# Experts' results sent to their tokens' rows and added by eight plain transfers; the experts' first product in full fp32

## The chip, the cores and the metric

The kernel runs on one core of one Trainium2 chip. The metric is the device time of one execution in microseconds (us), the median of several runs. The engines are named as the profile names them: PE (TensorE, the matmuls), PEld (its weight loads), DVE (VectorE), ACT (ScalarE), POOL (GpSimd), SP (SyncE, which here only issues transfers). A name with a q, such as SPq, is the engine's own queue of instructions.

## The reference

One transformer layer over x of shape (4, 1024, 128), all fp32. `xn` is the layer norm of x. The result is `x + attention(xn) + ffn(xn)`.

The attention has 8 heads and low-rank projections (32 columns): scores over 128 + 32 dimensions, softmax over all 1024 keys, the values from the same 32-column latent, and an output product.

The ffn is a mixture of 8 experts with the best 2 taken for each token:

```python
logits = xf @ gate_w                                   # 4096 tokens x 8 experts
top_w, top_idx = jax.lax.top_k(logits, TOP_K)          # 2 of 8
top_w = jax.nn.softmax(top_w)
h = gelu(einsum('td,edf->tef', xf, w1) + b1)           # 128 -> 512
y = einsum('tef,efd->ted', h, w2) + b2                 # 512 -> 128
out = einsum('ted,te->td', y, combine)                 # weights of the chosen two
```

## The kernel before

**Attention.** Heads are taken four at a time (`GROUP`), queries 512 at a time (`QC`). This makes 16 blocks (`NBLOCKS`) of 16 units (`BLOCK`), 256 units in all; a unit is one tile of 128 keys for two of the four heads. Every engine runs a loop `slot(u)` over the units in program order. In a unit PE makes the scores (lines 1141 and 1142, two matmuls in fp32r each for two heads), ACT takes their exponentials into a ring of 8 tiles (`probs`, line 626), and PE multiplies those by the values (line 1155). PE also makes, 22 units ahead, a product whose row maxima DVE takes (lines 1178 and 969). POOL adds the exponentials of five of the eight key tiles of a block into `psum` (`add_probs`, line 462: 10 adds in a block), so that PE has to sum only the rest (`sums_of`, line 1101). ACT may write a place of the ring again only when POOL has added what stood there. PE's small products between (queries, biases, sums, outputs) use one PSUM bank, `aux`, in an order worked out by `aux_in_slot`. The sums of block b are made in the fourth unit of block b + 1; those of block 7 are made on entering the experts' stage.

**Routing.** During units 0 to 19 DVE chooses the experts, counts, and gives each of the 8192 (token, choice) pairs a slot among 39 tiles of 256 slots, all slots of a tile belonging to one expert. From unit 28 on, `dispatch` on POOL sends the normalised rows with their weight as a 129th column to these slots in HBM: 64 indirect transfers of 128 rows (line 478), two of every three units. ACT fetches the rows it sends ahead of that (`load_stage`).

**Experts.** After unit 127 (`EXPERTS_AT` = 128) all engines turn to the 39 tiles. For tile i PE transposes the slots (`slots_in`, line 1204), forms the hidden layer (`hidden`, line 1213), its product with w2 (`output`, line 1223) and transposes the result back (`slots_out`, line 1232). The order on PE in a tile is slots_in(i+1), output(i), hidden(i+1), slots_out(i). DVE splits w1 and the slots into a high and a low fp32r part (lines 885 to 897), so that `hidden` is three fp32r matmuls for each of four column groups; ACT applies gelu (line 579); DVE adds the bias (`yT`, line 904) and multiplies by the token's weight (`y_out`, line 912); POOL stores the tile with one plain transfer (line 485). SP issues for each tile, in this order, the slots xg(i), w1(i+1), w2(i) and the biases (lines 344, 338, 352, 355); the loads that go by the tile's expert read its number from SBUF first. The slots of a tile may be loaded when `y_out` of the tile three earlier is written.

**Second half.** Then units 128 to 255 follow, as before. During them POOL gathers the experts' rows back, token by token, with an indirect transfer that adds in flight (`fetch`, line 496): 64 of them, each of 128 rows, spread from unit 130 to unit 232 at 13/8 units apart. The last 22 units (234 to 255) have no maxima left to make.

The lines that carry the order on POOL and on PE at the turn:

```python
for j in range(len(FETCHES)):
    if fetch_unit(j) == u:
        fetch(j)
...
add_context(EXPERTS_AT - 1)
fill(("sums", EXPERTS_AT // BLOCK - 1, 0))
pe.wait_ge(max_done, EXPERTS_AT + LEAD)
pe.wait_ge(aux_read, AUX_BEFORE["sums", EXPERTS_AT // BLOCK - 1, 0] + 1)
slots_in(0)
hidden(0)
```

Of the kernel before, what the change touches and what calls it, by code (L numbers as in the profile page):

```python
# [4 lines left out]
FP32 = mybir.dt.float32  # L5
# [7 lines left out]
P = 128  # L13
# [3 lines left out]
QC = 512  # L17
# [25 lines left out]
ROW = D + 1  # L43
DISPATCH_AT = 28
FETCHING = 4
# [3 lines left out]
C_COLS = {"bo": D, "upper": P, "ones": P, "falling": E, "tile_no": NTILES}  # L49
# [51 lines left out]
def added(b):  # L101

    return ADDED if b < NBLOCKS - 1 else ADDED - 2
# [10 lines left out]
FETCH_ORDER = [t for b in (2, 3, 0, 1) for t in range(b * KT, (b + 1) * KT)]  # L114
FETCHES = [(n - 2 * k, k) for n in range(NT + 2) for k in range(TOPK) if 0 <= n - 2 * k < NT]


def fetch_unit(j):

    return EXPERTS_AT + 2 + j * 13 // 8  # L120

# [5 lines left out]
def moe_transformer_layer(nc, x, up, weights, wo, consts, w1, w2, b12, out):  # L127
    with ExitStack() as ctx:
# [7 lines left out]
        xT_st = sb("xT_st", [P, 2, QC])  # L136
# [32 lines left out]
        first_w = sb("first_w", [P, 2, NT])  # L169
# [4 lines left out]
        ys_dram = nc.dram_tensor("y_sorted", (NTILES * SLOTS, D), FP32).ap()  # L174
# [9 lines left out]
        w2_t = xT_st  # L184
        xg = sb("xg", [P, 3, 2, ROW])
        b12_t = sb("b12_t", [P, 2, FT + 1])
# [19 lines left out]
        w1_hl = sb("w1_hl", [P, 2, 2, F], FP32R)  # L206
        xgT = sb("xgT", [P, 2, 2, SLOTS], FP32R)
        h_t = sb("h_t", [P, 2, FT * SLOTS])
        sb("unused", [P, 2 * QC * 2])
        y_out = sb("y_out", [P, 2, 2, D])  # L210
        yT = sb("yT", [P, SLOTS])

# [41 lines left out]
        rows_fetched = [sem(f"rows_fetched{i}") for i in range(FETCHING)]  # L254
# [4 lines left out]
        w2_in = [sem(f"w2_loaded{i}") for i in range(2)]  # L259
        b_in = [sem(f"expert_biases_loaded{i}") for i in range(2)]  # L260
        xgT_ready = sem("xgT_ready")
        xgT_copied = sem("xgT_copied")
        xgT_high = sem("xgT_high")
        w1_high = sem("w1_high")
        w1_split = sem("w1_split")
# [6 lines left out]
        y_stored = [sem(f"y_stored{i}") for i in range(2)]  # L272
# [34 lines left out]
        def _(sp):  # L307
# [27 lines left out]
            def load_w1(i):  # L335
                if i >= 2:
                    sp.wait_ge(w1_split, i - 1)
# [3 lines left out]
            def load_tile(i):  # L341
# [5 lines left out]
                if i < NTILES - 1:  # L347
                    load_w1(i + 1)
                e = expert(i)
                if i >= 2:  # L350
                    sp.wait_ge(yT_copied, i - 1)
# [41 lines left out]
            for b in range(-1, EXPERTS_AT // BLOCK):  # L393
                in_block(b)
# [959 lines left out]
```

## Time and profile before

| what | value |
|---|---|
| median of 3 runs | 887.4 us (886.64 to 888.25) |
| the profiled execution | 884.57 us |
| its span, first to last instruction | 882.7 us |
| PE, POOL, DVE, ACT busy | 92%, 69%, 61%, 46% of the span |
| mean granted TensorE clock | 0.957 of full speed |

The span is what the profile's times count in; the execution's own time has 1.87 us around it. Busy shares are means over stages with different limits, so they don't say which engine sets the end in a stage. The stages by the trace: start and routing up to about 135 us, attention of the first half up to 389, experts 389 to 551, attention of the second half up to 883.

### The profile page before, as it was taken

To read this page: it belongs to the slowest core of one execution; us is meant where nothing else is said; L and a number is where in the kernel's file an instruction comes from. 1 tells how busy PE (TensorE), PEld (TensorE's weight loads), DVE (VectorE), ACT (ScalarE), POOL (GpSimd) and SP (SyncE) were. 2 spreads that over 40 slices of the span, in tenths; PEclk is the share of its full clock that TensorE was granted. 3 is DMA by queue.
4 is the path that set the end of the run, shared out by engine and by line. 5 is a ranking of instruction groups with operands and counts; after the bars stand their busy time and mean duration, and the time that the engine had idled before them with its cause. 6 is when DMAs were issued, how large, how long until landed. Compare 5 with 4: busy or idle time off the path is not lost.

```text
span 882.7 us, 12626 instructions
## 1 busy us (share of the span) xinstructions
PE 814.8 (92%) x4324; PEld 495.0 (56%) x4324; DVE 536.3 (61%) x841; ACT 405.1 (46%) x605; POOL 609.2 (69%) x367
## 2 busy tenths in 40 slices
PE   6787989999999999968999999999898989998896
PEld 5444445455545545536999998555453535453443
DVE  5889696565656656545777776665464646563102
ACT  4442444555555555533444444554454535453442
POOL 2460827699999999991111112799999999999990
PEclk9887999999999999988999999999999989998888
DMA  9920000111111111115777775012111111111211
GB/s 240 186 75 1 1 0 10 41 51 38 52 41 49 51 43 44 44 32 171 211 212 214 216 215 156 14 28 32 15 29 16 30 19 26 22 23 22 49 51 34
DMA packets 95990, 61.92 MB, mean 70 GB/s; under 512 B 16439, under 2 KB 86455, under 8 KB 95895
## 3 DMA queue, kind: packets, MB, share of 16 engines
q1 hardware_dynamic: 74088, 43.39, 19.7%
q0 software_dynamic: 13136, 13.54, 6.9%
q10 hardware_dynamic: 8704, 4.20, 1.7%
q8 instruction: 35, 0.57, 0.3%
q14 instruction: 27, 0.22, 0.1%
HBM read 41.77 MB, written 18.81 MB: 69 GB/s over the span
## 4 chain that ended last, share of the span: by engine, by line
PE 54%; POOL 29%; DVE 7%; issue 5%; DMA 2%; ACT 2%; SPq 1%; POOLq 0%; DVEq 0%; ACTq 0%
POOL psum L462 19%; POOL acc L496 10%; PE ps L1141 9%; PE ps L1178 8%; PE ps L1155 8%; PE ps L1142 7%; PE ps L1223 6%; PE ps L1213 5%; PE ps L1101 4%; DVE mcol L969 3%; DMA xg<-x_sorted 1%; PE ps L1204 1%; PE ps L1035 1%; PE ps L1067 1%; ACT probs L626 1%
## 5 line engine op out<-in xcount | busy, mean ns | idle before, releaser
L969 DVE TENSOR_REDUCE mcol<-ps 128x1 f32<-128x1024 f32 x256 | 313.1, 1224 | 227.6 <-PE ps L1178 227.0
L626 ACT ACTIVATE probs<-ps 128x1024 f32<-128x1024 f32 x256 | 260.4, 1024 | 287.3 <-PE ps L1142 250.2
L462 POOL TENSOR_TENSOR psum<-psum,probs 128x1024 f32<-128x1024 f32 x124 | 313.9, 2641 | 2.5 <-ACT probs L626 1.7
L1141 PE MATMUL ps<-q_hh,k_lh 128*128 128x512 f32 x512 | 220.7, 431 | 0.7 <-DVE y_out L912 0.7
L1142 PE MATMUL ps<-q_l,k_h 67*128 67x512 f32 x512 | 205.3, 401 | 0.0
L1178 PE MATMUL ps<-k_lh,q_hh 128*128 128x512 f32 x512 | 171.1, 417 | 17.4 <-DVE mcol L969 14.1
L1141 PEld LDWEIGHTS ps<-q_hh,k_lh 128*128 128x128 f32 x512 | 97.8, 191 | 139.4 <-ACT probs L626 89.7
L1155 PE MATMUL ps<-probs,ckv 128*32 128x512 f32 x1024 | 138.4, 613 | 8.1 <-ACT probs L626 8.1
L462 POOL TENSOR_TENSOR psum<-probs 128x1024 f32<-128x1024 f32 x32 | 82.2, 2635 | 68.1 <-ACT probs L626 37.3
L1178 PEld LDWEIGHTS ps<-k_lh,q_hh 128*128 128x128 f32 x512 | 84.5, 195 | 66.4 <-issue 59.8
L485 POOL DMA_DIRECT2D y_sorted<-y_out x39 | 27.9, 715 | 127.9 <-DVE y_out L912 123.3
L496 POOL DMA_INDIRECT acc<-y_sorted,slot_of x64 | 99.2, 1550 | 12.3 <-issue 6.7
L1142 PEld LDWEIGHTS ps<-q_l,k_h 67*128 67x128 f32 x512 | 98.4, 192 | 15.8
L579 ACT ACTIVATE h_t<-ps,b_t 128x256 f32<-128x256 f32 x156 | 61.3, 476 | 82.1 <-DMA b_t<-b 45.3
L1223 PE MATMUL ps<-h_t,xT_st 128*128 128x256 f32 x312 | 74.9, 383 | 0.1
L478 POOL DMA_INDIRECT x_sorted<-stage,slot_of x64 | 62.7, 980 | 12.8 <-issue 6.4
L1213 PE MATMUL ps<-xgT,w_hl 128*128 128x256 f32 x468 | 69.7, 299 | 1.1 <-DVE xgT L887 1.1
L1213 PEld LDWEIGHTS ps<-xgT,w_hl 128*128 128x128 f32 x468 | 61.5, 191 | 3.2 <-DVE w_hl L897 1.3
L1223 PEld LDWEIGHTS ps<-h_t,xT_st 128*128 128x128 f32 x312 | 56.9, 192 | 6.9 <-issue 0.4
L1155 PEld LDWEIGHTS ps<-probs,ckv 128*32 128x32 f32 x1024 | 20.3, 108 | 55.1 <-issue 41.5
L927 DVE TENSOR_TENSOR q_l<-ps,q_hh 64x512 fp32r<-64x512 f32 x64 | 43.0, 672 | 2.1 <-ACT q_hh L584 2.1
L584 ACT ACTIVATE q_hh<-ps 128x512 fp32r<-128x512 f32 x64 | 37.9, 592 | 12.2 <-PE ps L1067 12.1
(142 smaller groups left out, 600.3 us busy)
## 6 DMA issues: line engine op xcount, KB each, us to landing
w_t<-w SPq DMA_DIRECT2D x39, 256.0 KB, 3.1
xT_st<-w SPq DMA_DIRECT2D x39, 256.0 KB, 3.2
x_sorted<-zero_row SPq DMA_DIRECT2D x1, 5031.0 KB, 34.8
xg<-x_sorted SPq DMA_DIRECT2D x39, 129.0 KB, 2.7
y_sorted<-y_out POOLq DMA_DIRECT2D x39, 128.0 KB, 2.9
stage<-x_normalised ACTq DMA_DIRECT2D x32, 128.0 KB, 2.1
packed_w<-reciprocals SPq DMA_DIRECT2D x15, 256.0 KB
acc<-x SPq DMA_DIRECT2D x4, 512.0 KB, 6.7
```

Source lines behind the costliest of these rows:

```text
L462: pool.tensor_tensor(psum[:, pair, :], before, probs[:, u % PROBS, :], ALU.add).then_inc(pool_added, 1)
L478: pool.indirect_dma_start(out=xs_dram, out_offset=bass.IndirectOffsetOnAxis(ap=slot_of[:, k, t:t + 1], axis=0), in_=stage[:, t % STAGED, k ...
L496: pool.indirect_dma_start(out=acc[:, t, :], out_offset=None, in_=ys_dram, in_offset=bass.IndirectOffsetOnAxis(ap=slot_of[:, k, t:t + 1], a ...
L579: act.activation(h_t[:, i % 2, f * SLOTS:(f + 1) * SLOTS], ps[:, f * 512:f * 512 + SLOTS], ACT.Gelu, bias=b12_t[:, i % 2, f:f + 1]).then_i ...
L626: act.activation(probs[:, u % PROBS, :], sc[u % 2], ACT.Exp, scale=SCALE).then_inc(probs_ready, 1)
L969: dve.reduce_max(mcol[:, m // BLOCK % 2, m % BLOCK:m % BLOCK + 1], sc[1] if early_max(m) else mx, AX.X).then_inc(max_done, 1)
L1141: pe.matmul(sc[u % 2][:, here], k_lh[:, at:at + P], q_hh[:, q, :], start=True, stop=False)
L1142: last = pe.matmul(sc[u % 2][:, here], k_h1[0:QS, at:at + P], q_l1[0:QS, q, :], start=False, stop=True)
L1155: last = pe.matmul(cx[h * DC:(h + 1) * DC, :], ckv[:, block_of(b)[0] * KT + kt, :], probs[:, (u - 1 + h // 2) % PROBS, h % 2 * QC:(h % 2 + ...
L1178: last = pe.matmul(place[:, c * QC:(c + 1) * QC], q_hh[:, q, tile], k_lh[:, at + c * QC:at + (c + 1) * QC], start=True, stop=True)
L1213: last = pe.matmul(ps[:, f * 512:f * 512 + SLOTS], w1_hl[:, i % 2, w, f * P:(f + 1) * P], xgT[:, i % 2, v, :], start=(w == v), stop=(w == 1))
L1223: last = pe.matmul(mx[:, 512:512 + SLOTS], w2_t[:, i % 2, f * P:(f + 1) * P], h_t[:, i % 2, f * SLOTS:(f + 1) * SLOTS], start=(f == 0), st ...
```

## The change

The experts' results no longer go to HBM in slot order to be gathered by 64 indirect transfers. Each slot carries, in a 130th column, the row at which its result belongs (choice, then partition, then tile; unused slots carry a large number and are turned to rows that nobody reads). In the experts' stage POOL sends each half tile to these rows with an indirect transfer, two for each tile. In the second half eight plain transfers with an add, 512 KB each, add the rows onto `acc`.

`hidden` becomes one fp32 matmul for each column group, on w1 as it is loaded; the splits by DVE go. The first slots are dispatched at unit 24 in place of 28. POOL adds three key tiles in place of five in block 7 (`added`), and PE sums the other two. On PE slots_in(0) comes ahead of the sums of block 7 and hidden(0) right behind them, without the wait for their reading; the table of gelu is loaded ahead on ACT; the scores of unit 128 come between the last output and the last slots_out. w2 and the biases come as one packed transfer into three buffers, and SP's order is w1(i), xg(i), w2(i). xg has its rows in another order, two adjacent ones for each partition.

```diff
-DISPATCH_AT = 28
+DISPATCH_AT = 24
+NOWHERE = TOPK * NTOK
...
-    return ADDED if b < NBLOCKS - 1 else ADDED - 2
+    return ADDED - 2 if b in (EXPERTS_AT // BLOCK - 1, NBLOCKS - 1) else ADDED
...
+FETCH_AT = {EXPERTS_AT + 2: (2, 0), EXPERTS_AT + 6: (3, 0), EXPERTS_AT + 14: (2, 1), EXPERTS_AT + 18: (3, 1),
+            EXPERTS_AT + 40: (0, 0), EXPERTS_AT + 46: (1, 0), EXPERTS_AT + 56: (0, 1), EXPERTS_AT + 62: (1, 1)}
...
             def load_w1(i):
                 if i >= 2:
-                    sp.wait_ge(w1_split, i - 1)
+                    sp.wait_ge(hidden_ready, (i - 1) * FT)
...
+            def load_w2(i):
+
+                if i >= 3:
+                    sp.wait_ge(yT_copied, i - 2)
+                sp.dma_start(w2_t[:, i % 3, :], w2[bass.ds(expert(i), 1), :, :].rearrange("a p d -> p (a d)"))\
+                    .then_inc(w2_in[i % 3], 16)
+
+            def load_slots(i):
                 if i >= 3:
                     sp.wait_ge(y_copied, i - 2)
                 sp.dma_start(xg[:, i % 3, :, :],
-                             xs_dram[i * SLOTS:(i + 1) * SLOTS, :].rearrange("(a p) d -> p a d", p=P))\
+                             xs_dram[i * SLOTS:(i + 1) * SLOTS, :].rearrange("(p a) d -> p a d", a=2))\
                     .then_inc(x_in[i % 3], 16)
...
+            sp.wait_ge(routed, 1)
+            load_w1(0)
+            load_w2(0)
+            load_w1(1)
             for i in range(STAGED):
                 sp.wait_ge(rows_sent[i], NT * TOPK // STAGED * 16)
+            load_slots(0)
+            load_slots(1)
+            load_w2(1)
+            for i in range(2, NTILES):
+                load_w1(i)
+                load_slots(i)
+                load_w2(i)
...
-            def store_tiles():
+            def send_tiles():
+
                 for i in range(NTILES):
                     pool.wait_ge(y_copied, i + 1)
-                    pool.dma_start(ys_dram[i * SLOTS:(i + 1) * SLOTS, :].rearrange("(a p) d -> p a d", p=P),
-                                   y_out[:, i % 2, :, :]).then_inc(y_stored[i % 2], 16)
+                    for a in range(2):
+                        pool.indirect_dma_start(
+                            out=y_dram, out_offset=bass.IndirectOffsetOnAxis(ap=dst_of[:, i % 4, a:a + 1], axis=0),
+                            in_=y_out[:, i % 4, a, :], in_offset=None).then_inc(y_stored[i % 4], 16)
...
+            def fetch(b, k):
+
+                if k > 0:
+                    pool.wait_ge(rows_fetched[b], k * 16)
+                elif b < 2:
+                    pool.wait_ge(aux_read, AUX_BEFORE["out", EXPERTS_AT // BLOCK - 1, 0] + 1)
+                rows = y_dram[k * NTOK:(k + 1) * NTOK, :].rearrange("(p t) d -> p t d", t=NT)
+                here = slice(b * KT, (b + 1) * KT)
+                pool.dma_start(acc[:, here, :], rows[:, here, :], accum_op=ALU.add).then_inc(rows_fetched[b], 16)
...
             for u in range(-LEAD, EXPERTS_AT):
                 slot(u)
+            act.activation(spare[:, 1:2], spare[:, 0:1], ACT.Gelu)
...
             def slots_transposed(i):
                 dve.wait_ge(xgT_ready, i + 1)
+                if i >= 2:
+                    dve.wait_ge(hidden_ready, (i - 1) * FT)
+                dve.tensor_copy(xgT[:, i % 2, :], mx[:, 0:SLOTS]).then_inc(xgT_copied, 1)
...
+                if i >= 4:
+                    dve.wait_ge(y_stored[i % 4], i // 4 * 32)
+                dve.tensor_tensor(dst_of[:, i % 4, :], xg[:, i % 3, :, ROW - 1], C["nowhere"][:, 2 * i:2 * i + 2], ALU.min)
...
             def hidden(i):
 
-                pe.wait_ge(w1_split, i + 1)
+                pe.wait_ge(w1_in[i % 2], (i // 2) * 16 + 16)
                 pe.wait_ge(xgT_copied, i + 1)
                 for f in range(FT):
-                    for w, v in ((0, 0), (0, 1), (1, 0)):
-                        last = pe.matmul(ps[:, f * 512:f * 512 + SLOTS], w1_hl[:, i % 2, w, f * P:(f + 1) * P],
-                                         xgT[:, i % 2, v, :], start=(w == v), stop=(w == 1))
-                    last.then_inc(hidden_ready, 1)
+                    pe.matmul(ps[:, f * 512:f * 512 + SLOTS], w1_t[:, i % 2, f * P:(f + 1) * P], xgT[:, i % 2, :],
+                              start=True, stop=True).then_inc(hidden_ready, 1)
...
             def experts():
 
                 add_context(EXPERTS_AT - 1)
+                pe.wait_ge(max_done, EXPERTS_AT + LEAD)
+                slots_in(0)
                 fill(("sums", EXPERTS_AT // BLOCK - 1, 0))
-                pe.wait_ge(max_done, EXPERTS_AT + LEAD)
+                hidden(0)
                 pe.wait_ge(aux_read, AUX_BEFORE["sums", EXPERTS_AT // BLOCK - 1, 0] + 1)
-                slots_in(0)
-                hidden(0)
...
                     if not last:
                         hidden(i + 1)
+                    else:
+                        scores(EXPERTS_AT, 0)
+                        scores(EXPERTS_AT, 1)
                     slots_out(i)
```

## Rows read from the trace of the kernel before

**Rows 1.** Busy time by stretch: engines with counts, granted clock, DMA share, GB/s.

```profile
core 0: us, PE busy (x) PEld busy (x) DVE busy (x) ACT busy (x) POOL busy (x), PEclk, DMA share, GB/s
134.75:357.83 223.08, 223.07 (x1184) 120.48 (x1188) 138.37 (x143) 118.88 (x168) 201.81 (x119) 1.00 0.14 42
...
388.94:405.20 16.26, 8.24 (x41) 3.50 (x41) 2.97 (x7) 3.07 (x5) 7.02 (x5) 0.64 0.32 93
405.20:547.37 142.17, 140.48 (x910) 128.97 (x911) 108.07 (x262) 60.09 (x154) 26.48 (x37) 0.99 0.72 207
547.37:594.10 46.73, 44.48 (x219) 25.62 (x217) 29.20 (x33) 24.20 (x30) 36.32 (x19) 1.00 0.11 21
594.10:844.20 250.10, 230.73 (x1165) 121.69 (x1164) 123.91 (x125) 115.12 (x134) 239.12 (x124) 0.94 0.16 25
844.20:882.70 38.50, 30.77 (x193) 15.04 (x192) 6.66 (x9) 13.61 (x14) 16.41 (x8) 0.94 0.17 49
```

**Rows 2.** Waits from 594 to 844 us: us in total, times, longest.

```profile
ACT probs L626 <- POOL psum L462: 37.1, 19, 3.1
```

**Rows 3.** Instruction groups of the whole span: count, busy us, mean ns, idle before.

```profile
L496 POOL DMA_INDIRECT acc<-y_sorted,slot_of x64 | 99.2, 1550 | 12.3 <-issue 6.7 <-POOL psum L462 5.6
L478 POOL DMA_INDIRECT x_sorted<-stage,slot_of x64 | 62.7, 980 | 12.8 <-issue 6.4 <-POOL psum L462 5.5 <-ACT stage L612 0.5
L485 POOL DMA_DIRECT2D y_sorted<-y_out x39 | 27.9, 715 | 127.9 <-DVE y_out L912 123.3 <-issue 4.6
```

**Rows 4.** POOL in order of time, blocks 7 and 9: start, us, instruction, idle before.

```profile
364.28 4.75 POOL L462 TENSOR_TENSOR psum<-probs 128x1024 f32<-128x1024 f32 x2
...
603.29 1.54 POOL L496 DMA_INDIRECT acc<-y_sorted,slot_of  x1 [0.16 <-POOL psum L462]
...
607.41 1.54 POOL L496 DMA_INDIRECT acc<-y_sorted,slot_of  x1 [0.16 <-POOL psum L462]
```

**Rows 5.** The chain around the turn to the experts: start, us, what.

```profile
357.83 2.71 PE ps L1101 x24
388.94 6.12 issue
395.06 5.36 PE ps L1101 x24
...
405.20 2.87 PE ps L1223 x8
```

**Rows 6.** Transfers of the whole span: count, KB each, us from issue to landing.

```profile
x_sorted<-stage,slot_of POOLq DMA_INDIRECT x64, 2.3
...
packed_c<-consts SPq DMA_DIRECT2D x1, 215.5 KB, 7.5
```

**Rows 7.** The chain within one tile of the experts' stage: start, us, what.

```profile
451.51 1.73 PE ps L1223 x8
453.24 1.43 PE ps L1213 x12
455.11 1.73 PE ps L1223 x8
```

**Rows 8.** Two tiles in order of time, and how xg's loads land in the stage.

```profile
443.50 0.61 DVE L912 TENSOR_SCALAR y_out<-ps,xg 128x128 f32<-128x128 f32 x2
444.14 0.38 SPq L344 DMA_DIRECT2D xg<-x_sorted  x1
447.48 0.44 PE L1204 MATMUL ps<-packed_w,xg 128*128 128x128 f32 x2 [0.41 <-DMA xg<-x_sorted]
DMA to landing us min/median/max: 2.1/2.7/3.5
```

**Rows 9.** PE's first scores after the experts, in order of time.

```profile
550.98 0.50 PE L1141 MATMUL ps<-q_hh,k_lh 128*128 128x512 f32 x1 [0.70 <-DVE y_out L912]
```

**Rows 10.** Two adjacent 512-column matmuls of PE in the last block.

```profile
852.96 0.40 PE L1141 MATMUL ps<-q_hh,k_lh 128*128 128x512 f32 x1
853.20 0.40 PE L1142 MATMUL ps<-q_l,k_h 67*128 67x512 f32 x1
```

More of the change, by code:

```diff
@@ L253, in moe_transformer_layer @@
         rows_sent = [sem(f"rows_sent{i}") for i in range(STAGED)]
-        rows_fetched = [sem(f"rows_fetched{i}") for i in range(FETCHING)]
+        rows_fetched = [sem(f"rows_fetched{i}") for i in range(B)]
         weighted = sem("weighted")
@@ L271, in moe_transformer_layer @@
         y_copied = sem("y_copied")
-        y_stored = [sem(f"y_stored{i}") for i in range(2)]
+        y_stored = [sem(f"y_stored{i}") for i in range(4)]
         scores_ready = sem("scores_ready")
@@ L408, in _ @@
                     store(2 * KT, 3 * KT)
-            for i in range(FETCHING):
-                sp.wait_ge(rows_fetched[i], NT // FETCHING * TOPK * 16)
+            for b in range(2):
+                sp.wait_ge(rows_fetched[b], TOPK * 16)
             store(0, 2 * KT)
@@ L511, in _ @@
                     dispatch(at // 3 * TOPK + at % 3)
-                for j in range(len(FETCHES)):
-                    if fetch_unit(j) == u:
-                        fetch(j)
+                if u in FETCH_AT:
+                    fetch(*FETCH_AT[u])
         @block.scalar
@@ L611, in load_stage @@
                     .then_inc(staged[t % STAGED], 16)
-                act.activation(here[:, :, D], first_w[:, :, t], ACT.Copy).then_inc(weighted, 1)
+                act.activation(here[:, :, D:ROW], tags[:, :, t, :], ACT.Copy).then_inc(weighted, 1)
             def exponentials(u):
                 act.wait_ge(scores_ready, u + 1)
-                if u == EXPERTS_AT + PROBS - 1:
-                    for i in range(2):
-                        act.wait_ge(y_stored[i], (NTILES + 1 - i) // 2 * 16)
+                if u == EXPERTS_AT + PARTED:
+                    for i in range(4):
+                        act.wait_ge(y_stored[i], (NTILES + 3 - i) // 4 * 32)
                 if u >= PROBS:
@@ L946, in add_out @@
                 if batch >= 2:
-                    for i in range(FETCHING):
-                        dve.wait_ge(rows_fetched[i], (batch - 1) * KT // FETCHING * TOPK * 16)
+                    dve.wait_ge(rows_fetched[batch], TOPK * 16)
                 first = batch * KT + c * (KT // 2)
@@ L1090, in add_sums @@
                 pe.wait_ge(probs_ready, (b + 1) * BLOCK)
-                for kt in range(ADDED - 1, KT):
-                    last = sums_of(b, kt, aux, kt == ADDED - 1, kt == KT - 1)
+                for kt in range(added(b) - 1, KT):
+                    last = sums_of(b, kt, aux, kt == added(b) - 1, kt == KT - 1)
                 last.then_inc(sums_ready, 1)
```

118 lines of the change are left out of this document (39 added, 79 removed).

## The prediction, made before the changed kernel ran

> **What bounds the kernel now.** I read the busy time by stretch first, because the kernel changes its limit from stage to stage, then who waits for whom in each stretch, then the order of time where a stretch shows idle time. I cut the stretches at the sums of a block, so that two of them hold the same six blocks of work: 134.75 to 357.83 in the first half, 594.10 to 844.20 in the second.
>
> In the first of these PE is busy 223.07 of 223.08 us at full clock: PE is the bound, 37.2 us a block. In the second the six blocks take 250.10 us, PE is busy 230.73 of them at a mean granted clock of 0.94 (so part of even this is at the lower of the two levels, 1.2 and 2.4 GHz), and POOL is busy 239.12 [rows 1]. The waits agree: ACT waits 37.1 us for POOL's adds, 19 times [rows 2]. What POOL has there, and does not have to that amount in the first half, are the 64 gathers that add, 1550 ns each [rows 3]. From one gather to the next with one add between them it is 607.41 - 603.29 = 4.12 us; an add by itself takes 4.75 / 2 = 2.37, so a gather costs POOL 1.75 us with its gap [rows 4]. A block has 10 adds (23.7), 9.8 gathers (17.2) and one product of 1.3: 42.2 us, against 37.2 for PE. So POOL is the bound of the second half.
>
> In the experts' stage PE is busy 140.48 of 142.17 us [rows 1]. A tile repeats every 3.60 us, of which 1.73 is `output` (8 fp32 instructions), 1.43 `hidden` (12 fp32r ones) and 0.44 the transposes [rows 7]. The stage's mean is 142.17 / 38 = 3.74, so 0.14 a tile is waiting, mostly for xg. At the turn into the stage PE stands still for 6.12 us and then makes the sums of block 7 in 5.36 us, which took 2.71 at full clock in block 6 [rows 5]; the granted clock of this stretch is 0.64 [rows 1].
>
> **The change, part by part.**
>
> *The 64 gathers go, 8 plain transfers come.* POOL's work in a block falls to 25 us, and PE's 37.2 sets the pace. Of the six blocks in the second half, units 234 to 243 have no maxima (two matmuls each) and four queries are missing, against the first half: 24 matmuls at 0.24 us [rows 10], 5.7 us. The six blocks then take 223.1 - 5.7 = 217.4 in place of 250.1: **-32.7 us**. The tail from 844.20 on is already paced by PE and the last products, with POOL at 16.41 of 38.50 [rows 1]: no change. What an adding plain transfer costs POOL the trace does not show. Below: a plain store of 256 rows, 0.72 us. Above: 1024 rows of 512 bytes at the adding gather's price for 128, 8 x 1.55 = 12.4 us [rows 3]. A plain store's price for each row, 0.715 / 256, times 1024 gives 2.9; I take 2.9, as it too is a plain transfer. Four stand in block 8, 11.6 us together, and POOL has 37.2 - 25 = 12 us to spare in a block and a ring of 8 units beside it: hidden, 0. Without this cover it would be 8 x 2.9 = 23 us. The rows are needed some 30 units later, so their landing matters little.
>
> The Trainium skill, "DMA: Bandwidth & Descriptors", section "Why a DMA increments its semaphore by 16 and not by 1", says that one descriptor moves one contiguous run of the last dimension; the last dimension here is 128 elements, so by that rule a transfer has 1024 descriptors if nothing joins them. If POOL pays for each as for a row of an adding gather, this is the upper bound, which is a rival below.
>
> *The scatters in the experts' stage.* POOL issues two indirect transfers a tile in place of one plain store: 2 x (0.98 + 0.2) = 2.4 us (12.8 us of gaps over 64), or 2 x (1.55 + 0.2) = 3.5 [rows 3] if they cost as much as the adding ones. Both are under the tile's period of 3.9, and `y_out` has four buffers: 0. POOL has nothing else there.
>
> *`hidden` in fp32.* It has the shape of `output`, 4 fp32 matmuls of 128x256, so 1.73 in place of 1.43: the tile's least period is 3.90. The DVE splits that go were beside PE. The wait for xg shrinks: its load is issued when `y_out` is written (443.50 + 0.61, issue 444.14); PE comes to the transposes at 447.48 - 0.41 = 447.07, 2.9 us later, and the load lands in 2.7 us (2.1 to 3.5) [rows 8]. With a tile 0.3 longer there are 3.2 us for it. It has half as many rows, but w1 now goes just ahead of it. I take 0.02 for the wait, 3.92 in all: 38 x 3.92 = 149.0 in place of 142.2, **+6.8 us**. Bounds: no wait at all, 148.2 (+6.0); every load landing in 3.5, 3.90 + 0.3 = 4.20, 159.6 (+17.4).
>
> *The turn.* Before: from 388.9 to the first `output` at 405.2 [rows 5]. After, POOL is not waited for: its add of unit 114 began at 364.28 [rows 4]; with dispatch 4 units earlier four transfers of 1.15 are left among the adds of units 114 to 119, the last behind the fifth: 364.3 + 5 x 2.37 + 4 x 1.15 = 380.8. The last rows land 2.3 later [rows 6] and xg(0) 2.7 after that with 0.4 for its issue, at 386.2, some 2.7 us ahead of 388.9; the loads of w1 and w2 go earlier. PE then runs slots_in 0.44, sums with 40 instructions in place of 24, 2.71 x 40 / 24 = 4.5 at full clock, hidden(0) 1.73, slots_in(1) 0.2: 6.9 us, so the first `output` starts at 395.8 in place of 405.2. **-9.4 us**; gelu's table is loaded beside the sums. The two more key tiles that PE sums (1.8 us) are in this. If the clock stayed low it would be 5 us less. Queued behind PE's new wait for xg(0) are the sums, and behind those ACT's `sums_sb`; if xg(0) is late, they all are.
>
> *The end of the stage.* The scores of unit 128 fill the waits for `yT` and `y_out`, of which the latter is 0.70 [rows 9]: **-0.7**, between 0 and -0.9.
>
> *The start.* The constants grow from 215.5 KB by 72.7 KB ahead of two loads of x [rows 6], one small memset on POOL and one DVE copy in routing come: between 0 and +1, I take **+0.4**. POOL's dispatching 4 units earlier puts 3 to 4 transfers, 4 us, into block 1; POOL was busy 201.81 of 223.08 us in these six blocks, 21 us idle [rows 1], which covers it, and later blocks carry the same load as before: 0 (4 us if the idle time lies elsewhere). SP's loads ahead of the wait for the rows: 0, its queue holds nothing else then.
>
> Sum: -32.7 + 6.8 - 9.4 - 0.7 + 0.4 = **-35.6 us**. The profiled execution's own time was 884.57, so 849.0; the median of the runs shown is 2.8 above it, so 851.8, say **852 us**.
>
> **Rivals.**
>
> *xg comes late.* For it: 0.72 DMA share in the stage, w1's 256 KB issued within a microsecond ahead of xg, and a load that is already waited for in places [rows 1, 8]. Against: xg and w2 have fewer, longer rows, and 0.3 us more time. At 3.5 to 3.6 us a load the tile takes 4.20 to 4.30, 0.28 to 0.38 over my 3.92, times 38: **863 to 866**. The same place would be hit if the first xg is late by some us.
>
> *An adding plain transfer costs POOL 12.4 us.* POOL then has 99 us more, four of them in block 8: 50 us against 12 us to spare and some 12 us of ring, so about 25 us are paid there, and 5 to 10 in blocks 10 and 11: **875 to 887**. Against: the plain store has 256 rows in 0.72 us [rows 3].
>
> *The scatters bound the experts' stage (slower).* One mechanism: POOL's time for two scatters a tile. It decides from the point where it eats the 35.6 us, 0.94 a tile, a period of 4.86, that is 2.2 us for a scatter beside its gap of 0.2. At 2.7 us the period is 5.8 and the stage 220 us in place of 149: **923**. For it: indirect transfers are the dearest on POOL, and these write HBM while four other streams run. Against: the dispatch's were 0.98 with the same 128 rows [rows 3].
>
> *The gap at the turn stays*, as xg(0) or POOL is late: the -9.4 becomes -3, **858**. For it: a margin of 2.7 us worked out from many steps.
>
> **How the numbers follow.** Forecast 0.72 (847 to 858), xg late 0.11, adding transfer 0.06, turn 0.06, scatters 0.05 (of which 0.01 stays below the crossing and is faster still). The likeliest gives 852. The forecast's own range is 847 to 858 from the bounds of wait, turn and start; to leave out no more than 2 in 10 I take 846 to 866, which takes in the turn and part of the late xg. What a measurement of this kernel tells from no change is 0.2%, 1.8 us: faster 0.94, same 0.02, slower 0.04.
>
> **What the profile after would show.** Right: no wait of ACT's exponentials for POOL in the second half, a mean clock near 1.00 there, six blocks in 217 to 219 us; tiles 3.90 to 3.95 us apart, POOL busy about two thirds of the stage; the sums of block 7 begun within 1 us of the last product of unit 127, at full clock. Wrong: PE idle before line 1204 for xg, POOL rows of the adding transfers above 5 us, scatters above 1.6 us, or a wait of PE for the rows at the turn.

## The result and the profile after

The changed kernel takes 859.6 us (858.2 to 863.3, 4 runs), the kernel before on the same chip 887.8 (886.6 to 893.1, 4 runs): a ratio of 0.968, 95% interval 0.964 to 0.972, 28.2 us less. 852 was predicted, within 846 to 866.

The profiled execution took 863.25 us with a span of 861.4, the slowest of its four. The same kernel was profiled once more (after_again below): 859.79 us with a span of 858.0. I use both, because the first has 5 us in the start that the second has not. The profiled execution of before, 884.57, is 3.3 us under this median of before, so differences of profiles come out smaller than the 28.2. The busy time of the first by stretch (engines with counts, granted clock, DMA share, GB/s), cut at the same events as before:

```profile
core 0: us, PE busy (x) PEld busy (x) DVE busy (x) ACT busy (x) POOL busy (x), PEclk, DMA share, GB/s
140.00:363.70 223.70, 223.66 (x1181) 120.79 (x1180) 138.30 (x143) 119.12 (x170) 205.37 (x122) 1.00 0.15 44
...
395.27:401.84 6.57, 6.57 (x52) 3.08 (x52) 0.42 (x1) 3.00 (x8) 0.00 (x0) 1.00 0.00 0
401.84:556.32 154.48, 150.63 (x760) 129.84 (x759) 56.92 (x188) 64.11 (x153) 70.88 (x74) 1.00 0.67 191
556.32:603.60 47.28, 45.62 (x217) 26.81 (x216) 29.29 (x34) 24.01 (x29) 31.27 (x18) 0.96 0.25 46
603.60:823.30 219.70, 219.12 (x1166) 117.84 (x1165) 123.84 (x125) 114.30 (x134) 153.09 (x71) 1.00 0.12 24
```

Against [rows 1] the six blocks of the second half go from 250.10 to 219.70 us, PE is busy in 219.12 of them at full clock, and POOL's busy time falls from 239.12 to 153.09: the bound has moved from POOL to PE. ACT's exponentials wait for POOL once in these blocks (us, times, longest), where it was 19 times [rows 2]:

```profile
ACT probs L627 <- POOL psum L462: 2.4, 1, 2.4
```

The stretch before the first `output` has the clock at 1.00 where it was 0.64. In the experts' stage PE is idle for 3.85 of 154.48 us, and the 38 steps from one tile to the next take 4.07 us each.

What POOL issues, as groups of the whole span (busy us, mean ns, idle before), and how the transfers land:

```profile
L487 POOL DMA_INDIRECT y_of_tokens<-y_out,dst_of x78 | 74.7, 958 | 97.5 <-DVE y_out L904 85.6 <-issue 11.9
L478 POOL DMA_INDIRECT x_sorted<-stage,slot_of x64 | 63.0, 984 | 12.8 <-issue 6.7 <-POOL psum L462 5.3 <-ACT stage L613 0.5
L501 POOL DMA_DIRECT2D acc<-y_of_tokens x8 | 7.4, 928 | 0.0
...
acc<-y_of_tokens POOLq DMA_DIRECT2D x8, 512.0 KB, 6.0
```

So 64 gathers of 1550 ns [rows 3] have become 8 transfers of 928 ns (683 to 1297), and a scatter costs what the dispatch's costs, 958 ns.

The whole difference, stage by stage, from the two profiles of the kernel after. "Sums" is PE's product for the sums of a block. The stage runs here from the start of the first to the start of the last instruction of `output`, 1.5 us more than the 38 steps from tile to tile.

| piece | before | after | after_again | predicted change | measured |
|---|---|---|---|---|---|
| start, to the sums of block 0 | 134.75 | 140.0 | 135.4 | +0.4 | +5.3, +0.7 |
| six blocks, first half | 223.1 | 223.7 | 223.7 | 0 | +0.6 |
| turn, to the first `output` | 47.4 | 38.1 | 38.0 | -9.4 | -9.2, -9.4 |
| experts' stage | 143.7 | 156.0 | 159.1 | +6.8 | +12.3, +15.4 |
| end of stage, to the sums of block 8 | 45.2 | 45.8 | 44.4 | -0.7 | +0.6, -0.8 |
| six blocks, second half | 250.1 | 219.7 | 219.7 | -32.7 | -30.4 |
| rest | 38.5 | 38.1 | 37.7 | 0 | -0.4, -0.8 |
| sum | 882.7 | 861.4 | 858.0 | -35.6 | -21.3, -24.7 |

**Where the missing part went.** The chain through one tile of the stage (start, us, what):

```profile
401.84 1.73 PE ps L1208 x8
403.57 1.74 PE ps L1199 x8
...
405.33 0.27 SPq L327
...
406.04 0.34 SPq L332
...
406.42 3.73 DMA xg<-x_sorted
...
410.20 0.44 PE ps L1191 x2
```

and the same place in order of time:

```profile
405.56 0.61 DVE L904 TENSOR_SCALAR y_out<-ps,xg 128x128 f32<-128x128 f32 x2 [1.39 <-PE ps L1217]
...
406.04 0.34 SPq L332 DMA_DIRECT2D w_t<-w  x1
...
406.42 0.43 SPq L345 DMA_DIRECT2D xg<-x_sorted  x1
...
410.20 0.44 PE L1191 MATMUL ps<-packed_w,xg 128*128 128x128 f32 x2 [0.73 <-DMA xg<-x_sorted]
```

`hidden` ends at 405.31. SP waits for that with its next w1, then reads the expert's number (line 327), and issues w1 at 406.04 and xg at 406.42. `y_out`, which frees the slots' buffer, is written at 405.56 + 0.61 = 406.17. xg needs both, and w1's place in the queue is the later of the two by 0.25 us. It lands at 410.15, 0.73 us after PE wanted it. In all 37 tiles xg is issued 0.38 to 0.40 us behind w1. The waits for xg in the stage (us, times, longest):

```profile
PEld ps L1191 <- DMA xg<-x_sorted: 6.4, 11, 1.0
PE ps L1191 <- DMA xg<-x_sorted: 3.4, 7, 0.8
```

PEld, which loads the weights of a matmul ahead of it, waits in 11 tiles; PE's seven waits are seen in tiles where PEld waits too, so they are the same waits and the two rows are not added. The recorded expectations count both rows (9.8 us in this profile); below I give PEld's alone.

The load itself did not get faster, though the stage now moves its bytes in well under half the packets: 18544 in the stage against 42646 before, at a DMA share of 0.67 against 0.72, and xg's median landing is 2.8 us against 2.7 [rows 8].

### The profile page after: what moved, and what is told of

The parts are those of the page before. It is cut to its first block, busy times and chain, and to the rows that moved or that the text cites. A ratio compares the mean times of both kernels' runs of the same rounds, so it can differ in the third digit from the quotient of the medians.

```text
span 861.4 us, 12085 instructions
## 1 busy us (share of the span) xinstructions
PE 817.8 (95%) x4184; PEld 495.1 (57%) x4184; DVE 485.0 (56%) x764; ACT 409.0 (47%) x606; POOL 553.9 (64%) x347
## 4 chain that ended last, share of the span: by engine, by line
PE 84%; DVE 8%; DMA 4%; ACT 2%; issue 1%; SPq 1%; DVEq 0%; ACTq 0%
PE ps L1128 16%; PE ps L1142 14%; PE ps L1165 14%; PE ps L1129 13%; PE ps L1208 6%; PE ps L1199 6%; PE ps L1088 5%; DVE mcol L958 3%; DMA xg<-x_sorted 3%; PE ps L1054 2%; PE ps L1095 1%; PE ps L1191 1%; ACT probs L627 1%; PE ps L1022 1%; PE ps L1217 1%
## 5 line engine op out<-in xcount | busy, mean ns | idle before, releaser
L627 ACT ACTIVATE probs<-ps 128x1024 f32<-128x1024 f32 x256 | 260.1, 1024 | 271.0 <-PE ps L1129 267.6
L462 POOL TENSOR_TENSOR psum<-psum,probs 128x1024 f32<-128x1024 f32 x120 | 285.4, 2434 | 5.8 <-ACT probs L627 4.9
L462 POOL TENSOR_TENSOR psum<-probs 128x1024 f32<-128x1024 f32 x32 | 78.0, 2448 | 142.3 <-PE ps L1088 103.2
L487 POOL DMA_INDIRECT y_of_tokens<-y_out,dst_of x78 | 74.7, 958 | 97.5 <-DVE y_out L904 85.6
L580 ACT ACTIVATE h_t<-ps,w_t 128x256 f32<-128x256 f32 x156 | 65.8, 472 | 90.4 <-PE ps L1199 90.4
L1199 PE MATMUL ps<-stage,w_t 128*128 128x256 f32 x312 | 73.8, 379 | 0.0
L1208 PE MATMUL ps<-h_t,w_t 128*128 128x256 f32 x312 | 73.8, 379 | 0.0
L478 POOL DMA_INDIRECT x_sorted<-stage,slot_of x64 | 63.0, 984 | 12.8 <-issue 6.7
L1199 PEld LDWEIGHTS ps<-stage,w_t 128*128 128x128 f32 x312 | 59.2, 190 | 8.8 <-issue 0.8
L1208 PEld LDWEIGHTS ps<-h_t,w_t 128*128 128x128 f32 x312 | 56.2, 190 | 6.0
L904 DVE TENSOR_SCALAR y_out<-ps,xg 128x128 f32<-128x128 f32 x78 | 23.8, 346 | 53.5 <-PE ps L1217 53.5
```

The costliest lines, as they stand in the source:

```text
L462: pool.tensor_tensor(psum[:, pair, :], before, probs[:, u % PROBS, :], ALU.add).then_inc(pool_added, 1)
L478: pool.indirect_dma_start(out=xs_dram, out_offset=bass.IndirectOffsetOnAxis(ap=slot_of[:, k, t:t + 1], axis=0), in_=stage[:, t % STAGED, k ...
L487: pool.indirect_dma_start(out=y_dram, out_offset=bass.IndirectOffsetOnAxis(ap=dst_of[:, i % 4, a:a + 1], axis=0), in_=y_out[:, i % 4, a, : ...
L580: act.activation(h_t[:, i % 2, f * SLOTS:(f + 1) * SLOTS], ps[:, f * 512:f * 512 + SLOTS], ACT.Gelu, bias=w2_t[:, i % 3, FT * D + f:FT * D ...
L627: act.activation(probs[:, u % PROBS, :], sc[u % 2], ACT.Exp, scale=SCALE).then_inc(probs_ready, 1)
L1199: pe.matmul(ps[:, f * 512:f * 512 + SLOTS], w1_t[:, i % 2, f * P:(f + 1) * P], xgT[:, i % 2, :], start=True, stop=True).then_inc(hidden_re ...
```

## The experiments

Two kinds of explanation stood for the stage's loss: xg is issued too late (SP's order, or the wait for its buffer), or it lands too late because others use the DMA engines beside it (the scatters, w1). For the gain, the question was which part belongs to the gathers and which to the turn. Medians of one group below were taken on the same chip, so they compare within the group; where a kernel was run once I compare stretches of its profile. How much such a stretch differs by itself can be read from the six profiles whose kernels have the change's own code in the experts' stage (after, after_again, and d1, t1, a2 and a1 below, of which d1 changes only the stores): their stages are 156.0, 159.1, 156.4, 156.0, 154.6 and 158.6 us.

### The loss in the experts' stage

**The changed kernel once more.** No edit.

> The changed kernel unaltered, for a second profile. The first one stood at 863.3 us while the other executions were 858.2 to 859.9. If the late start (sums of block 0 at 140.0 us against 134.8 before) belongs to the change, it is there again; if it belongs to that execution, the sums of block 0 come at 135 to 137 and the profiled time is about 859. The experts' stage should again take 154 us from the first to the last output product.

860.8 us (857.8 to 864.5, 4 runs), ratio 0.967 (0.962 to 0.971). The start is at 135.4. The stage is 159.1, or 157.6 in the expectation's measure, 3.6 us above the 154 expected, with PEld waiting 9.6 us for xg in 12 tiles.

**xg ahead of w1 on SP.**

```diff
-                load_w1(i)
                 load_slots(i)
+                load_w1(i)
                 load_w2(i)
```

> The changed kernel with xg(i) issued ahead of w1(i) on SP. Theory A (xg is late because w1's 256 KB go 0.4 us ahead of it): xg lands in 2.3 to 2.6 us instead of 2.8 (up to 3.8), PE's waits for xg (9.8 us by the profile) all but vanish, the stage takes 148 to 150 us in place of 154.5, the whole 4 to 6 us less. Theory B (xg is late because it may only be issued once y_out is written, whatever goes ahead of it): landing and stage within 1.5 us of the changed kernel. Theory C (fp32 hidden costs PE more than 0.3 us a tile): no change.

856.9 us, ratio 0.960 (0.955 to 0.964); stage 154.6, PEld's waits for xg 4.2 us in 7 tiles.

```profile
405.30 0.61 DVE L904 TENSOR_SCALAR y_out<-ps,xg 128x128 f32<-128x128 f32 x2 [1.40 <-PE ps L1217]
405.94 0.33 SPq L345 DMA_DIRECT2D xg<-x_sorted  x1
```

xg is now issued 0.03 us after `y_out` is written (405.30 + 0.61 = 405.91), where it was 0.25 after (406.17 and 406.42): one gate is gone, and the other opens only a quarter of a microsecond earlier. Most tiles are 3.89 us apart, with 0.3 to 0.8 more in about every sixth. The median is 3.9 us under that of the changed kernel on this chip, but the stage of 154.6 is no shorter than the shortest of the six above, and the start alone can differ by that much. So whether this edit by itself brings anything is not shown; the stage of 148 to 150 that was expected from it if w1's traffic were the cause did not come.

**A fourth buffer for xg**, SP's order as in the change.

```diff
-xg = sb("xg", [P, 3, 2, ROW])
+xg = sb("xg", [P, 4, 2, ROW])
...
-                if i >= 3:
-                    sp.wait_ge(y_copied, i - 2)
+                if i >= 4:
+                    sp.wait_ge(y_copied, i - 3)
```

> The changed kernel with four buffers for xg in place of three, so that each load may be issued a tile (3.9 us) earlier; order of transfers as in the changed kernel. Theories A and B: no wait for xg is left, stage 148 to 149 us, the whole 5 to 6 us less. Theory C: the stage stays at 154.

859.5 us, ratio 0.966 (0.962 to 0.970); stage 157.3 in place of the expected 149, PEld's waits 8.0 us in 14 tiles. I had taken the buffer for the gate. SP's issues in order of time show that it is not the one that counts:

```profile
442.26 0.34 SPq L332 DMA_DIRECT2D w_t<-w  x1
442.64 0.43 SPq L345 DMA_DIRECT2D xg<-x_sorted  x1
443.83 0.34 SPq L339 DMA_DIRECT2D w_t<-w  x1
446.34 0.34 SPq L332 DMA_DIRECT2D w_t<-w  x1
446.72 0.44 SPq L345 DMA_DIRECT2D xg<-x_sorted  x1
```

The buffer is free a tile earlier, but xg still leaves 0.38 us behind w1.

**Both edits together.**

> Both edits at once: four buffers for xg, and xg(i) ahead of w1(i) on SP, so that xg's issue waits neither for y_out of three tiles earlier nor for the hidden product two tiles earlier, which in the changed kernel and in the four-buffer one gates w1 and, behind it in SP's order, xg. Theory E (xg's issue is held by the order on SP, and its landing of 2.6 to 4.5 us then ends past PE's 3.9 us period): no wait of PE for xg is left but a rare one, stage 148 to 151 us, the whole 6 to 9 us under the changed kernel and 2 to 5 under xg first alone. If PE's waits come from something else than xg's issue, the stage stays at 153 or more.

> The four-buffer, xg-first version once more, beside the one with the split, so that the two are timed on the same chip in the same rounds: 852 to 855 us, every tile 3.89 us after the other, the sums of block 0 at 134 to 141 us.

853.9 us, ratio 0.960 (0.957 to 0.963), and in another group 852.6, ratio 0.958 (0.955 to 0.960). The stage is 149.2 us in both, outside the 154.6 to 159.1 of the six, and no wait for xg is left. By the ratios, from three chips, this is clear of the change (0.967) and not of xg first alone (0.960); it is the stage that separates them. SP's issues and PE's chain:

```profile
442.71 0.34 SPq L339 DMA_DIRECT2D w_t<-w  x1
443.09 0.44 SPq L345 DMA_DIRECT2D xg<-x_sorted  x1
445.59 0.34 SPq L332 DMA_DIRECT2D w_t<-w  x1
```

```profile
441.30 1.73 PE ps L1208 x8
443.03 1.73 PE ps L1199 x8
444.75 0.22 PE ps L1217 x2
444.97 0.22 PE ps L1191 x2
445.19 1.73 PE ps L1208 x8
```

xg now leaves 2.5 us ahead of the next w1, and a tile takes 3.89 us: 445.19 - 441.30. The median landing is 3.5 us in both, longer than the 2.8 of the kernel that waits for it. So the loss was not in how fast the load is but in when it is issued.

**Plain stores in place of the scatters** (each half tile goes to its slots' rows in order, so that the wrong tokens get the results).

```diff
-                        pool.indirect_dma_start(
-                            out=y_dram, out_offset=bass.IndirectOffsetOnAxis(ap=dst_of[:, i % 4, a:a + 1], axis=0),
-                            in_=y_out[:, i % 4, a, :], in_offset=None).then_inc(y_stored[i % 4], 16)
+                        at = i * SLOTS + a * P
+                        pool.dma_start(y_dram[at:at + P, :], y_out[:, i % 4, a, :]).then_inc(y_stored[i % 4], 16)
```

> The changed kernel with each indirect scatter replaced by a plain store of the same 128 rows to rows in slot order (so the experts' results are added to the wrong tokens). Theory D (the scatters to HBM delay xg's landing): landing max under 3.3, waits for xg under 3 us, stage 149 to 151. If not the scatters: waits for xg 6 to 15 us and stage 153 to 158 as in the changed kernel.

861.5 us in one run, stage 156.4, PEld's waits for xg 6.8 us in 8 tiles, xg landing in 2.8: as with the scatters. So it is not the scattering that delays the loads; that the same bytes are written beside them was not taken away.

**The kernel before with `hidden` as one fp32 matmul for each column group**, everything else as before (the splits still run, and the high part alone is multiplied, so the product is less exact).

```diff
-                    for w, v in ((0, 0), (0, 1), (1, 0)):
-                        last = pe.matmul(ps[:, f * 512:f * 512 + SLOTS], w1_hl[:, i % 2, w, f * P:(f + 1) * P],
-                                         xgT[:, i % 2, v, :], start=(w == v), stop=(w == 1))
+                    last = pe.matmul(ps[:, f * 512:f * 512 + SLOTS], w1_hl[:, i % 2, 0, f * P:(f + 1) * P].bitcast(FP32),
+                                     xgT[:, i % 2, 0, :].bitcast(FP32), start=True, stop=True)
```

> The kernel before with the experts' first product alone made in fp32, on the high parts that DVE still makes (the low parts are left out of the product, so the result is a little coarser). Everything else as before. By the prediction's price PE's period is 3.90 in place of 3.60 us a tile and the waits for xg shrink: stage 148.5 to 150 us in place of 142.2, the whole +6 to +8 us. If fp32 costs more than its instructions show, or the waits for xg stay, +11 to +13 us.

895.5 us against 891.4, ratio 1.005 (1.003 to 1.008). The stage is 152.0 in place of 143.7 (150.4 against 142.2 in the expectation's measure, which was 148.5 to 150), and PEld's waits for xg are 1.4 us in 4 tiles. This separates the two parts of the stage's loss. With the product in fp32 alone, in the old order of loads, the tiles are 3.89 apart and the waits nearly vanish, which is what the prediction had reasoned; the stage's +8.3 is near its +6.8. The rest, +4.0 to +7.1, is what the change's stage takes beyond this, and the two edits to its loads take it all away (149.2). The medians of this pair differ by less, 4.1 us, and +8.3 rests on one profile of the kernel before: the same kernel without its gathers, below, has the same code in this stage and takes 146.5 us in it, against which this run is +5.5.

### The gain in the second half and at the turn

**The kernel before without the 64 gathers** (the experts' results are left out of the output).

```diff
-                for j in range(len(FETCHES)):
-                    if fetch_unit(j) == u:
-                        fetch(j)
```

with the waits of DVE and SP for the gathered rows.

> The kernel before without its 64 adding gathers (the experts' results are left out of the output). By the prediction POOL then no longer bounds the second half: the six blocks take 217 to 220 us in place of 250.1, ACT waits for no add of POOL, and the execution is 851 to 855 us. If another engine or the exponentials' loop sets that pace, they stay above 230.

The six blocks of the second half in its one run:

```profile
602.50:821.70 219.20, 218.67 (x1165) 117.59 (x1164) 123.85 (x125) 114.38 (x134) 148.40 (x66) 1.00 0.04 12
```

The six blocks take 219.2 us with nothing else changed, 0.5 less than in the changed kernel. So the gathers account for all of the gain there. The eight adding transfers cost nothing that can be seen: the same 0.5 lies between the two kernels in the six blocks of the first half (223.2 and 223.7), where neither has such a transfer. The turn is 47.4 us as before. The whole took 862.8 us where 851 to 855 was expected: its start is 5.5 us later than in the profile of before (140.3) and its experts' stage 2.8 longer, in code that the edit does not touch.

**PE's old order at the turn** (sums, then the wait for the last maxima and for their reading, then slots_in(0) and hidden(0)), the rest as in the change.

> The changed kernel with PE's old order at the turn: sums, the wait for their reading, slots_in(0), hidden(0). Prediction's reading: POOL's lag was most of the gap, the order hides the reading of the sums and the copy of the slots, so from the sums of block 6 to the first output product 39.5 to 40.5 us in place of 38.0. If the order alone had made the gain at the turn: 44 or more.

From the sums of block 6 to the first `output` 39.6 us, against 38.0 (858.7 us in one run). PE's instructions there:

```profile
391.12 3.62 PE L1088 MATMUL ps<-probs,packed_c 128*32 128x512 f32 x32
395.50 0.41 PE L1191 MATMUL ps<-packed_w,xg 128*128 128x128 f32 x2 [0.76 <-issue]
396.52 1.97 PE L1199 MATMUL ps<-stage,w_t 128*128 128x256 f32 x8 [0.61 <-DVE stage L891]
```

The two idle times, 0.76 and 0.61, are what slots_in ahead of the sums covers.

**POOL adds all five key tiles of block 7.**

```diff
-    return ADDED - 2 if b in (EXPERTS_AT // BLOCK - 1, NBLOCKS - 1) else ADDED
+    return ADDED if b < NBLOCKS - 1 else ADDED - 2
```

> The changed kernel, but POOL adds five key tiles in block 7 as in all others, so that PE sums three in place of five. Prediction's reading (the gap at the turn was POOL's lag): PE waits 3 to 6 us for POOL again before these sums, less 1.8 us for its shorter sums, and the granted clock sinks there; from the sums of block 6 to the first output product 40 to 43 us in place of 38.0. If POOL's earlier dispatch alone had done it, no wait, and 36.2 us.

40.7 us against 38.0 (860.2 us in one run). PE saves 16 matmuls and stands still for POOL's last adds, which end at 394.94; then it makes the sums at a lower clock (the second row is their stretch, columns as above):

```profile
395.04 1.12 PE L1088 MATMUL ps<-psum,packed_c 128*32 128x512 f32 x8 [2.68 <-issue]
...
395.04:399.52 4.48, 4.48 (x25) 1.16 (x25) 0.00 (x0) 0.00 (x0) 1.14 (x1) 0.62 0.00 0
```

The idle time is 2.7, just under the 3 to 6 that I expected; the stretch is as expected. Its 2.7 us are made of 2.7 of idle time, 1.8 for the clock (24 matmuls in 4.48 us, where block 6 takes 2.71 at full clock) and 1.8 less for the 16 matmuls saved. The sums of block 7 in the kernel before show the same, 5.36 us after 6.12 of idle time [rows 5].

**Dispatch from unit 28 again**, with the rest of the change.

```diff
-DISPATCH_AT = 24
+DISPATCH_AT = 28
```

> The changed kernel with the dispatch of the rows begun at unit 28 again. The last rows go 9 us later, so xg(0) lands near 396 in place of 387 us and PE waits for it at the turn: 4 to 7 us from the last product of unit 127, and the first output product 44 to 46 us after the sums of block 6 in place of 38.0. If the dispatch four units earlier were not needed: 38. The sums of block 0 stay where they are in the other runs, within 134 to 141 us.

39.4 us against 38.0, where 44 to 46 was expected (865.9 us in one run, with a start at 138.6):

```profile
394.83 0.41 PE L1191 MATMUL ps<-packed_w,xg 128*128 128x128 f32 x2 [1.46 <-DMA xg<-x_sorted]
```

The four units are 9.3 us of PE's time, and 1.46 of them were needed. Counted from the sums of block 6, POOL issued the last rows only 6.4 us later than in the change, and xg(0) then landed 2.1 us after its issue, where it takes 4.6 in the profile of the change.

### A version that beats both

The experiments say that the loads can be made to keep up, and that `hidden` in fp32 is then a pure cost on PE. **The change with both load edits and the fp32r split of before** (w1 and the slots split on DVE, three fp32r matmuls for each column group; with it w1's load waits for the split in place of the product, and some buffers lie elsewhere):

```diff
+                dve.tensor_copy(w1_hl[:, i % 2, 0, :], w1_t[:, i % 2, :]).then_inc(w1_high, 1)
...
+                dve.tensor_tensor(w1_hl[:, i % 2, 1, :], w1_t[:, i % 2, :], w1_hl[:, i % 2, 0, :].bitcast(FP32),
+                                  ALU.subtract).then_inc(w1_split, 1)
...
-                    pe.matmul(ps[:, f * 512:f * 512 + SLOTS], w1_t[:, i % 2, f * P:(f + 1) * P], xgT[:, i % 2, :],
-                              start=True, stop=True).then_inc(hidden_ready, 1)
+                    for w, v in ((0, 0), (0, 1), (1, 0)):
+                        last = pe.matmul(ps[:, f * 512:f * 512 + SLOTS], w1_hl[:, i % 2, w, f * P:(f + 1) * P],
+                                         xgT[:, i % 2, v, :], start=(w == v), stop=(w == 1))
```

> The four-buffer, xg-first version with the experts' first product in three fp32r matmuls on DVE's split parts again, as in the kernel before; all else of the change stays. By the prediction's price the fp32 product costs 0.3 us a tile wherever the loads keep up: the period goes from 3.89 to 3.60 us, the stage from 149 to 138 or 139, with 1 to 2 us given back at the turn, where the first split of w1 waits for the sums: the whole 8 to 11 us under the four-buffer, xg-first version, 843 to 846 us. Rival: DVE, 3.2 us of 3.6 with the splits beside POOL's scatters, or the loads of 3.5 us become the bound: period 3.7 to 3.9, 848 to 853 us.

839.7 us (838.9 to 841.4, 6 runs) against 889.7 for the kernel before, ratio 0.943 (0.940 to 0.945): 50 us less, where the change brought 28. This is below the 843 to 846 that was expected. The same kernel with the fp32 product took 852.6 on that chip, so going back to the split brings 12.8 us. The chain through a tile and the stretch of the stage:

```profile
442.50 0.22 PE ps L1216 x2
442.72 1.73 PE ps L1235 x8
444.45 1.38 PE ps L1225 x12
445.83 0.22 PE ps L1244 x2
```

```profile
399.80:536.50 136.70, 136.70 (x921) 128.68 (x919) 110.63 (x302) 61.18 (x155) 71.46 (x75) 1.00 0.74 215
```

A tile takes 1.73 + 1.38 + 2 x 0.22 = 3.55 us against 3.89 (3.60 was expected), PE is never idle, and 38 tiles give 12.5 us less (149.2 - 136.7). One microsecond goes back at the turn, where hidden(0) waits 1.33 us for DVE's split of w1. That makes 11.4; the rest of the 12.8 lies outside these two stretches. It is more than the 4.1 (medians) or 5.5 to 8.3 (stage) that the same edit costs in the kernel before, where tiles wait for xg at the shorter product and the longer one takes the waits' place.

## Why the prediction was right, and where it was wrong

**The second half: right in kind, 2.3 us too much.** The mechanism held: POOL off the path, clock 1.00, one wait of ACT for the adds, and the kernel without the gathers gives the same stretch. The forecast was 217.4, and 217 to 219 its sign of being right; it measured 219.70. The term that was mis-sized is "223.1 - 5.7". Single blocks show by how much: the first of the first half, the second of it, and the last of the six in the second half (columns as above):

```profile
140.00:176.70 36.70, 36.69 (x191) 19.31 (x190) 23.88 (x28) 19.73 (x28) 32.05 (x18) 1.00 0.12 38
176.70:214.11 37.41, 37.41 (x199) 20.28 (x198) 22.90 (x24) 19.83 (x28) 32.89 (x20) 1.00 0.14 43
...
790.63:823.30 32.67, 32.12 (x176) 16.36 (x175) 9.34 (x10) 17.47 (x19) 24.88 (x11) 1.00 0.09 26
```

Every other block of either half takes 37.4. The last one has the 24 matmuls less and is busy 5.3 us less, 0.22 each, but PE is idle 0.55 in it. The first one, which is in the base, is 0.7 short: it has eight instructions less on PE, as no output product is due in it yet. So of the 2.3 us, 0.7 is this short block, 0.55 the idle time and 0.4 the price of a matmul. The last 0.6 is in the base too: six blocks of the first half take 223.7 us in every version built on the change and 223.1 to 223.2 in those built on the kernel before, 0.1 in each block. It is not the dispatch (223.7 with unit 28 too). Its cause is open.

**The adding transfers: hidden as forecast, at a third of the price.** I took 2.9 us and it was 0.93, close to the lower bound of 0.72 and far from the 12.4 of the rival. By the rule of the Trainium skill, "DMA: Bandwidth & Descriptors", section "Why a DMA increments its semaphore by 16 and not by 1", there would be up to 1024 runs in such a transfer; the trace shows that POOL's time does not go by them as by the rows of an adding gather, 8 x 1.55 us. The rival of 12.4 us a transfer is refuted.

**The scatters: right.** 958 ns with 0.15 of gap, against 0.98 and 0.2 taken. POOL is busy 70.88 of 154.48 us in the stage, under half and not the two thirds that I named, and the rival with scatters of 2.7 us is refuted.

**The product in fp32: right.** 1.73 in place of 1.43 and a pure tile of 3.90: the tiles without a wait are 3.89 apart.

**The wait for xg: wrong, and the largest miss.** The step that failed is "I take 0.02 for the wait, 3.92 in all". It measured 154.5 / 38 = 4.07 and 157.6 / 38 = 4.15 us a tile, 0.2 to 0.3 of it above the 3.89 of a tile without a wait; PEld waits for xg in 11 and 12 of the tiles. The argument gave xg the time from `y_out` to the transposes, 3.2 us against a landing of 2.7, as in the order of loads before. But the change puts w1 ahead of xg, and on SP this is an order of waits and not only of bytes: w1's wait for `hidden`, and the read of the expert's number behind it, stand ahead of xg. I had counted w1 as traffic ("w1 now goes just ahead of it") and not costed it as a gate, although the diff shows the wait. I also put "half as many rows" in the scale against it, and that bought nothing. The single edits show why neither view alone is enough: without w1 ahead (154.6) or with a fourth buffer alone (157.3) the stage stays within the 154.6 to 159.1 of the change's own code, with both it is 149.2, all of the 7 to 10 that the two profiles of the change lie above it. The rival "xg comes late" had the place right, at 0.28 to 0.38 over my 3.92 a tile where 0.15 to 0.23 came, and the mechanism wrong: it had the load landing in 3.5 to 3.6 us, and it lands in 2.8 but leaves late. This wait is most of what lies between 852 and 860. 859.6 lies outside the 847 to 858 that the forecast's own bounds gave, and inside 846 to 866 because that range was widened for a late turn or xg.

**The turn: right to 0.2 us.** The sums of 40 matmuls take 4.43 us (4.5 forecast) at full clock, POOL is not waited for and xg(0) is there. Undone singly the parts give back 2.7 (POOL's adds, 1.8 of it by the clock), 1.6 (PE's order) and 1.4 (dispatch), 5.7 of 9.4. What is left was not taken apart; the sums of block 7 ran at a lower clock after 6.12 us of idle PE before [rows 1, 5] and at 1.00 now. The rival "the gap stays" is refuted, but by half the margin that I worked out: xg(0) took 4.6 us to land in place of 2.7 and was there at 393.5, 1.4 us ahead of PE's transposes at 394.9 and not 2.7. Dispatch at 28 made it late by 1.5, not by the 6 or more that I expected.

**The end of the stage: the number came by luck.** I took 0.7 off for the wait for `y_out`. That wait is still there, 0.70 us; what the scores of unit 128 cover is the wait for `yT` before it, 0.58 in the kernel before. In the first profile the time is lost again: behind the next idle time, 0.94 us, PE runs for 3.4 us at the lower of its two levels, 1.2 GHz, and in the second profile it does not. The last wait, and those 3.4 us in the first and in the second profile (columns as above):

```profile
559.90 0.72 PE L1165 MATMUL ps<-k_lh,q_hh 128*128 128x512 f32 x2 [0.70 <-DVE y_out L904]
...
562.10:565.50 3.40, 3.40 (x8) 2.67 (x9) 1.22 (x1) 1.44 (x2) 0.24 (x1) 0.50 0.06 19
...
560.60:564.00 3.40, 3.40 (x19) 2.02 (x19) 1.79 (x2) 2.21 (x3) 0.28 (x1) 1.00 0.06 19
```

Five of the eleven profiles of kernels built on the change have these 3.4 us, and their stretch is 1.4 to 1.6 us longer; none of the three built on the kernel before has them. What decides it is open.

**The start: +0.4 forecast, +5.3 in one profile and +0.7 in the other.** It does not belong to the change: over the 14 profiles the sums of block 0 begin anywhere from 134.4 to 140.3, in kernels built on either one. What separates them is in the last section.

## What to carry to other kernels

A queue that issues loads in program order, as SP did here, turns each wait in it into a wait of all loads behind it. When an order of loads changes, write down for each load the latest wait that stands ahead of it, its own included, and cost the latest one; the two gates here opened 0.25 us apart, and removing one of them gave nothing that the stage's spread let be seen, while removing both gave all. A slower product can look cheap while a load sets the pace beside it, so price it again once the loads keep up: here it was 4 to 8 us before and 12.8 after.

## What the runs showed of the hardware beyond that

In the routing DVE has tensor_tensor instructions of 128x256 with both inputs in SBUF. Each takes 0.42 us, but in some executions one of them takes 2.3 to 2.7. In the first profile of the changed kernel, DVE and POOL in order of time:

```profile
87.28 0.42 DVE L804 TENSOR_TENSOR w_t<-packed_c,ctxn 128x256 f32<-128x256 f32 x1
87.74 2.65 DVE L833 TENSOR_TENSOR w_t<-w_t 128x256 f32<-128x256 f32 x1
```

```profile
87.70 2.42 POOL L462 TENSOR_TENSOR psum<-probs 128x1024 f32<-128x1024 f32 x1 [29.09 <-ACT probs L627]
```

POOL's first add began 0.04 us ahead of it, and DVE ended 0.27 us after POOL. In the second profile the same instruction stood at 89.07, ahead of POOL's add at 89.90, and took 0.42:

```profile
89.07 0.42 DVE L833 TENSOR_TENSOR w_t<-w_t 128x256 f32<-128x256 f32 x1
```

Seven of the 14 profiles have a two-input instruction of DVE caught in this way behind POOL's first add, and these are the seven with a late start, 136.7 to 140.3 us; the seven without begin their first sums at 134.4 to 135.9. So a start that is 1 to 5 us longer goes with a coincidence of a few tenths of a microsecond. The Trainium skill, "SBUF — State Buffer", section "Who interferes with whom", states that a DVE instruction with two SBUF inputs contends with a GpSimd instruction that reads SBUF, and its section "SBUF: two separate sides" that the one that starts first holds the port for the whole instruction. The trace agrees, at 2.65 us in place of 0.42. What decides in an execution which comes first, and why 2.2 us on DVE become up to 5 at the first sums, was not tried. Part of it may be the clock: from 92 to 97 us PE is granted 0.50 in the first profile of the changed kernel and 1.00 in the second.
